# Content scores of a relative-position attention, issued as four products of 32 columns in place of one of 128

## What was changed

For each tile, the product of the 128 content rows with the keys is issued as four products, each with 32 of the rows as weights and the same keys as moving data, into the 32 partitions of the tile that the position products of that group add to. What is computed is the same.

```diff
                 all_rows = stage_c[:, par, :].rearrange("k (m g) -> k m g", g=NQ)[:, :, q]
-                mm(bank, all_rows, stage_k[:, par, :], start=True, stop=False, skip_group_check=True)
+                for j in range(4):
+                    mm(bank[32 * j:32 * j + 32, :], all_rows[:, 32 * j:32 * j + 32], stage_k[:, par, :],
+                       start=True, stop=False, skip_group_check=True)
                 for j in range(4):
                     a0 = 128 * j + NI * q
                     o = bank[32 * j:32 * j + 32, :]
```

## The program it belongs to

```python
q = heads(x @ Wq + bq)
k = heads(x @ Wk + bk)
val = heads(x @ Wv + bv)
pos = (_sinusoid_pos_emb(S, D) @ Wp + bp).reshape(S, H, P).transpose(1, 0, 2)
content_score = jnp.einsum('bhsp,bhtp->bhst', q + u, k)
pos_score = _relative_shift(jnp.einsum('bhsp,htp->bhst', q + v, pos))
score = (content_score + pos_score) / jnp.sqrt(jnp.float32(P))
weights = jax.nn.softmax(score, axis=-1)
out = jnp.einsum('bhst,bhtp->bhsp', weights, val)
return out.transpose(0, 2, 1, 3).reshape(B, S, D) @ Wo + bo
```

## Where the time went without the edit

| | before |
|---|---|
| time, median of 3 | 478.98 us |
| profiled execution, span | 479.2 us |
| TensorE products, busy | 405.9 us (85%) in 6078 |
| TensorE weight loads, busy | 251.0 us (52%) in 6078 |
| VectorE, busy | 398.0 us (83%) |
| ScalarE, busy | 262.3 us (55%) |
| VectorE, from one row maximum to the next (297.70 to 299.96 us) | 2.26 us |
| VectorE's waits for scores, 150 to 420 us | 14.6 us in 14 waits, the longest 1.1 us |
| TensorE, a tile without values products (306.21 to 307.20 us) | 0.99 us |
| TensorE, from one values block to the next (299.71 to 318.94 us) | 19.23 us |
| share of the chain that ended last: PE, DVE, ACT | 68%, 10%, 5% |

### Profiler output for the unedited kernel

How to read it: one execution, slowest core, us unless ns; L and a number is a source line. 1 busy time by engine, 2 the same in 40 slices (tenths; PEclk the granted TensorE clock), 3 DMA queues, 4 the chain that set the end, 5 groups by cost and what they waited for, 6 DMA issues and landing times.

```text
span 479.2 us, 15550 instructions
## 1 busy us (share of the span) xinstructions
PE 405.9 (85%) x6078; PEld 251.0 (52%) x6078; DVE 398.0 (83%) x569; ACT 262.3 (55%) x646; POOL 115.5 (24%) x158
## 2 busy tenths in 40 slices
PE   1867875094699999999999999999999999877685
PEld 1556653032255655555556555565565555575464
DVE  5888886044699999999999999999999999939586
ACT  1666345031765655655656556556565665721981
POOL 5665644100412012022020120210201202005562
PEclk9998898568599999999999999999999999987998
DMA  7005149799313132131221321312203210400002
GB/s 203 1 1 181 39 154 312 212 183 162 82 24 77 19 87 64 27 82 41 54 74 19 82 61 27 80 39 56 72 16 86 63 24 7 78 25 1 1 24 66
DMA packets 68625, 34.83 MB, mean 73 GB/s; under 512 B 37137, under 2 KB 67377, under 8 KB 68465
## 3 DMA queue, kind: packets, MB, share of 16 engines
q1 hardware_dynamic: 67824, 33.42, 29.4%
q10 hardware_dynamic: 576, 0.80, 0.7%
q0 software_dynamic: 192, 0.18, 0.1%
HBM read 19.17 MB, written 11.01 MB: 63 GB/s over the span
## 4 chain that ended last, share of the span: by engine, by line
PE 68%; DVE 10%; SPq 7%; ACT 5%; issue 4%; DMA 4%; POOL 1%; POOLq 0%; DVEq 0%; ACTq 0%
PE pair L1101 19%; PE pair L1106 19%; PE pair L1132 13%; PE pair L1112 10%; SPq L353 4%; DVE xh L705 2%; PE pair L1016 2%; DMA v_rep<-pT 2%; PE pair L1117 2%; ACT v_rep L601 1%; PE pair L971 1%; DVE sqsum L814 1%; DVE v_rep L820 1%; ACT v_rep L589 1%; DMA x<-in_x 1%
## 5 line engine op out<-in xcount | busy, mean ns | idle before, releaser
L628 ACT ACTIVATE probs<-pair,negmax 128x512 f32<-128x512 f32 x256 | 173.6, 684 | 136.5 <-DVE negmax L886 136.4
L886 DVE TENSOR_REDUCE negmax<-pair 128x2 f32<-128x1024 f32 x128 | 152.7, 1193 | 35.1 <-PE pair L1117 35.1
L896 DVE STREAM_TRANSPOSE pT<-probs 128x1024 f32<-128x1024 f32 x128 | 157.2, 1228 | 10.8 <-ACT probs L628 10.8
L1101 PE MATMUL pair<-stage_k,stage_c 128*128 128x512 f16 x256 | 113.7, 444 | 27.3 <-DMA stage_k<-kc_scratch 16.6
L1106 PE MATMUL pair<-stage_z,stage_q 128*32 128x512 f16 x1024 | 114.2, 436 | 0.0
L511 POOL COPY v_diag<-v_rep 32x512 f32 (+1 forms) x60 | 36.5, 608 | 269.9 <-PE pair L1132 226.4
L1117 PE MATMUL pair<-stage_z,stage_q 128*32 128x510 f16 (+60 forms) x1024 | 97.2, 283 | 0.0
L1112 PE MATMUL pair<-stage_z,stage_q 128*32 128x8 f16 (+60 forms) x1024 | 94.9, 278 | 0.0
L1132 PE MATMUL pair<-pT,v_diag 128*32 128x128 f32 (+1 forms) x2176 | 86.1, 272 | 3.4 <-issue 3.3
L1101 PEld LDWEIGHTS pair<-stage_k,stage_c 128*128 128x128 f16 x256 | 36.8, 144 | 80.6 <-issue 60.1
L1132 PEld LDWEIGHTS pair<-pT,v_diag 128*32 128x32 f32 x2176 | 72.2, 115 | 3.8 <-issue 3.8
(11 more groups left out here) (108 smaller groups left out, 299.5 us busy)
## 6 DMA issues: line engine op xcount, KB each, us to landing
v_rep<-pT SPq DMA_DIRECT2D x16, 256.0 KB, 7.3
stage_z<-z_scratch SPq DMA_DIRECT2D x16, 254.0 KB
qs_scratch<-pT SPq DMA_DIRECT2D x12, 256.0 KB, 2.7
stage_q<-qs_scratch SPq DMA_DIRECT2D x126, 24.0 KB
stage_z<-z_scratch SPq DMA_DIRECT2D x16, 128.0 KB
qc_scratch<-pT SPq DMA_DIRECT2D x8, 256.0 KB, 3.0
kc_scratch<-pT SPq DMA_DIRECT2D x8, 256.0 KB, 3.2
stage_k<-kc_scratch SPq DMA_DIRECT2D x16, 128.0 KB
```

Source lines behind the costliest of these rows:

```text
L628: nc.scalar.activation(probs[:, q % 6, :], score_pair(q // 2)[:, q % 2, :], ACT.Exp, bias=negmax[:, q % 8:q % 8 + 1], accum_out=rowsum[:, ...
L886: nc.vector.tensor_reduce(negmax[:, 2 * n % 8:2 * n % 8 + 2], score_pair(n)[:, :, :], AX.X, ALU.max, negate=True).then_inc(max_ready, 1)
L896: nc.vector.transpose(pT[:, par, 2 * n:2 * n + 2, :].rearrange("p a s -> p (a s)"), probs[:, 2 * n % 6:2 * n % 6 + 2, :].rearrange("p a s ...
L1101: mm(bank, all_rows, stage_k[:, par, :], start=True, stop=False, skip_group_check=True)
```

## Expected

TensorE was taken to set each head's length, with the gain limited by VectorE's 1.04 us wait; about 0.9 us in each of 15 heads, 13.5 us, takes 479.0 to 465.5 us, range 461 to 475.

## On the chip

Change in run time: -3.4%.

The kernel after takes 462.74 us (median of 4, 461.34 to 464.76) against 477.81 us for the kernel before on the same chip: the ratio is 0.966, with a 95% interval of 0.958 to 0.973. That is 15.1 us less by the medians; the two profiled executions, 479.2 and 460.6 us, lie 18.6 us apart.

What follows compares the result with a forecast made beforehand.

Steps and rivals of the forecast that it cites:

- the passages: Two switches per tile between full array and column groups, which the change removes; no row showed what each costs.
- TensorE set the head: In the head loop TensorE's work sums to 19.4 us per head, measured 19.23; VectorE is 1.04 us behind it.
- the four products overlap: Content products on different column groups overlap, so a tile's new set takes 0.27 to 0.31 us instead of 0.37.
- The saving per tile: TensorE time saved in each head-loop tile: 0.06 to 0.10 us, over 16 tiles 1.0 to 1.6 us.
- the cap: VectorE, untouched by the change, limits the gain per head to its 1.04 us wait for scores.
- The sum: About 0.9 us gained in each of 15 heads, 13.5 us in all, taking 479.0 to 465.5 us.
- The strongest way to the other side: Three more weight loads per tile show: 0.39 us in 256 tiles, some 100 us; slower by over 2% given 0.07.

## Review

### Why the prediction was right

**The cause.** The kernel got faster because the change took away two passages per tile, from products on 32-column groups into the full-array product and out of it again, on TensorE, the engine that set each head's length. At each passage the weight load had not been hidden: TensorE's loads stood idle for 0.21 us ahead of a full-array product and 0.23 us behind it before. From 150 to 420 us the idle time ahead of score loads that no wait explains summed to 85.6 us before and to 1.5 us after. A tile fell from 0.99 to 0.66 us of TensorE, and VectorE's wait of 1.04 us per head went to zero. A kernel that kept the full-array products and only put those of two tiles next to each other took 463.71 us, against 462.74 us for the change and 478 us before, and its pair of tiles took 1.67 us for 1.98. So removing half of the passages was worth nearly the whole gain, with not one small content product in it; it could not be worth more, since VectorE sets the head from there on.

The Trainium skill, TensorEngine Tiling (Array Packing), section Key Properties, says that a change of the tiling mode, as against a change of tile, drains TensorE. The traces agree, at 0.31 us for one passage in and one out; with two products of 64 columns, a form of their own beside the 32-column ones, the idle times stayed, the tile took 1.05 us and the kernel 490.77 us.

**Point by point.**

- That TensorE set the head (19.4 us summed from its tiles, 19.23 measured) and VectorE waited 1.04 us for it was right; TensorE's share of the chain fell from 68% to 5%.
- That the four products overlap was right: they start their successors after 0.22 us, below the forecast 0.27 to 0.31.
- The saving per tile was mis-sized: 0.06 to 0.10 us were forecast, from the content part's time against that of position products. It was 0.33 us, since the position products of the same tile had paid for a passage too and fell from about 0.63 to 0.44 us. The forecast named the passages and left them without a price; the idle times of 0.21 and 0.23 us ahead of the loads were in the trace before and pointed to one.
- That error hardly reached the total, because the cap was right: VectorE, untouched, now sets the head. TensorE gained about 5 us per head (an estimate: 16 tiles at 0.29 to 0.33 us) where 1.0 to 1.6 were forecast, and the cap hid the difference. Changing only 4 of 16 tiles gave 462.84 us, the same as all 16; with the forecast saving it would have been 472 to 476 us. So the forecast time rests on the cap that was read rightly, not on the saving per tile.
- The cap itself was a little more than the wait. The head fell by 1.17 us, from 19.23 to 18.06, not 1.04. VectorE's instructions start about 0.1 us before the one ahead has ended (287.45 + 1.24 = 288.69 against a start at 288.59), which a wait had cost as well. The sum took 0.9 us per head, below its own cap and with no row for it. So 0.9 us in 15 heads, 13.5 us, was low: 1.17 us in 15 heads make 17.6 us, between the 15.1 us of the medians and the 18.6 us of the two profiled executions.
- The strongest way to the other side, loads that do not hide, did not happen with 32 columns: after the change loads follow without idle time. It is what did happen with 64 columns, to which the neighbours' form is foreign.

### What to carry to other kernels

Look at the idle time ahead of weight loads where products of different shape alternate: it points to what each change of shape costs (here 0.44 us of idle time per tile, of which 0.33 us came back), and grouping the products of one shape may bring as much as rewriting them in one shape (463.71 against 462.74 us). Once another engine sets the pace, stop: here changing four of sixteen tiles had the whole gain (462.84 us). And watch the size of a long loop: one more full-array product in four of sixteen tiles of the kernel after made it 35 us slower, by pauses at the turns of the loop.

### What the runs showed of the hardware that was not expected

- A loop that grows a little can lose much at its turns. The instruction queue moved 0.39 MB in 24 packets after the change; with 8 products and their weight loads more per turn of the loop (two heads) it moved 1.13 MB in 69, and VectorE waited 6.0 to 6.3 us at each of five turns. That TensorE waits there for its code fits both, but was not tried by itself.
- Such a pause costs twice. In a kernel that issues the content products twice in every second tile, TensorE had run at the full 2.4 GHz when it paused for 3.84 us (to 201.56 us); then the granted clock was 0.50, that is 1.2 GHz, and full again from 205 us. The first two tiles, for which VectorE was waiting, took 3.27 us (201.56 to 204.83 us); the first two of another head took 1.84 us at the full clock (300.79 to 302.63 us). The busy time by stretches of 1 us, the third column from the end being the granted clock:

```profile
200.00:201.00 1.00, 0.00 (x0) 0.00 (x0) 1.00 (x1) 0.88 (x3) 0.73 (x2) 1.00 0.63 170
201.00:202.00 1.00, 0.44 (x4) 0.22 (x8) 0.14 (x1) 0.56 (x2) 0.00 (x0) 0.65 0.65 159
202.00:203.00 1.00, 1.00 (x18) 0.50 (x14) 0.00 (x0) 0.00 (x0) 0.00 (x0) 0.50 0.22 51
...
205.00:206.00 1.00, 1.00 (x31) 0.85 (x26) 1.00 (x1) 0.00 (x0) 0.00 (x0) 1.00 0.29 52
```

- Loads hide further than one might read. The Trainium skill, TensorE: Matmul & The Clock Gate, section Part 3: Packing small matmuls — row/col tiling, says in its list of what overlaps that weight loads overlap with products under way only when their row groups differ; its text on the mechanism also lets a load go ahead when it targets the background weight buffer. Here all loads use all 128 rows, and they overlap: at 292.13 us of the kernel after, four 32-column loads run beside four products that fill all the column groups, and where two full-array products follow each other the second adds only 0.21 us. The measurement decides against the list.
